# A graph network kernel: the wide squares of the statistics pass move to other places in ScalarE's program

**Trace summary.** How to read it: one execution, slowest core, us unless ns; L and a number is a source line. 1 busy time by engine, 2 the same in 40 slices (tenths; PEclk the granted TensorE clock), 3 DMA queues, 4 the chain that set the end, 5 groups by cost and what they waited for, 6 DMA issues and landing times.

```text
span 2304.2 us, 35023 instructions
## 1 busy us (share of the span) xinstructions
PE 1992.7 (86%) x12741; PEld 796.4 (35%) x12741; DVE 2118.4 (92%) x2647; ACT 2163.6 (94%) x2988; POOL 48.5 (2%) x50
## 2 busy tenths in 40 slices
PE   5777777999999999999999999998799999999986
PEld 4555553333333333333333333332122222222226
DVE  5888878999999999999999999999899999999976
ACT  5999986999999999999999999999799999999986
POOL 0000000000000000000000000000000000001000
PEclk8999998999999999999999999999899999999997
DMA  4111104444444444444444444444799999999972
GB/s 123 43 42 38 40 22 144 184 181 185 180 185 180 184 180 184 180 184 180 183 181 183 182 182 182 182 183 166 300 360 367 358 362 366 360 367 363 363 269 74
DMA packets 221281, 470.49 MB, mean 204 GB/s; under 512 B 52345, under 2 KB 143289, under 8 KB 196537
## 3 DMA queue, kind: packets, MB, share of 16 engines
q1 hardware_dynamic: 220048, 467.91, 54.8%
q10 hardware_dynamic: 1064, 0.36, 0.1%
HBM read 254.25 MB, written 213.91 MB: 203 GB/s over the span
## 4 chain that ended last, share of the span: by engine, by line
ACT 38%; DVE 29%; issue 22%; PE 9%; DMA 1%; SPq 0%; ACTq 0%; POOLq 0%; POOL 0%; DVEq 0%
DVE diff L1353 10%; ACT hcopy L625 8%; ACT habs L625 8%; ACT yt L630 8%; ACT diff L613 7%; DVE diff L1358 5%; DVE ring L1085 4%; PE banks L784 3%; ACT banks L635 2%; PE banks L794 2%; DVE ring L1103 2%; ACT diff L615 1%; PE banks L870 1%; DVE adjt L1370 1%; PE banks L779 1%
## 5 line engine op out<-in xcount | busy, mean ns | idle before, releaser
L870 PE MATMUL banks<-diff,w1t 128*64 128x512 f32 x5136 | 1205.1, 602 | 129.4 <-ACT hcopy L625 57.3
L1213 DVE TENSOR_TENSOR diff<-ring 128x2048 f32<-128x2048 f32 x352 | 802.7, 2288 | 42.5 <-PE banks L870 42.5
L870 PEld LDWEIGHTS banks<-diff,w1t 128*64 128x64 f32 x5136 | 346.2, 136 | 862.8 <-issue 788.3
L1227 DVE TENSOR_SCALAR diff<-diff 128x2048 int32<-128x2048 int32 x354 | 418.4, 1221 | 0.0
L1353 DVE TENSOR_TENSOR diff<-ring 128x2048 f32<-128x2048 f32 x128 | 294.9, 2304 | 3.5 <-PE banks L870 3.5
L613 ACT ACTIVATE diff<-banks 128x2048 f32<-128x2048 f32 x128 | 238.6, 1864 | 2.8 <-PE banks L885 2.8
L630 ACT ACTIVATE yt<-habs,par 128x2048 f32<-128x2048 f32 x96 | 192.5, 2006 | 3.1
L630 ACT ACTIVATE yt<-hcopy,par 128x2048 f32<-128x2048 f32 x96 | 192.5, 2005 | 3.1
L625 ACT ACTIVATE hcopy<-banks 128x1024 f32<-128x1024 f32 x192 | 193.8, 1018 | 0.6 <-PE banks L870 0.6
L625 ACT ACTIVATE habs<-banks 128x1024 f32<-128x1024 f32 x192 | 193.8, 1018 | 0.3 <-PE banks L870 0.3
L885 PE MATMUL banks<-pick,yt 32*128 32x256 f32 x2560 | 184.9, 403 | 1.0 <-ACT ring L596 1.0
(11 more groups left out here) (215 smaller groups left out, 1931.2 us busy)
## 6 DMA issues: line engine op xcount, KB each, us to landing
kept<-hcopy SPq DMA_DIRECT2D x192, 512.0 KB, 2.9
kept<-habs SPq DMA_DIRECT2D x192, 512.0 KB, 2.9
hcopy<-kept SPq DMA_DIRECT2D x78, 1024.0 KB, 7.0
diff<-kept SPq DMA_DIRECT2D x76, 1024.0 KB, 7.2
habs<-kept SPq DMA_DIRECT2D x38, 1024.0 KB, 7.1
yt<-xrows SPq DMA_DIRECT2D x512, 40.0 KB, 2.0
adjt<-in_adj_dram SPq DMA_DIRECT2D x32, 256.0 KB, 2.8
diff<-in_x_dram SPq DMA_DIRECT2D x32, 128.0 KB, 2.1
```

The lines of the kernel that those rows point to most:

```text
L870: last = nc.tensor.matmul(dst[half * O:(half + 1) * O, bank * BANK:(bank + 1) * BANK], w1t[:, :], src[:, m * BANK:(m + 1) * BANK], start=T ...
L1213: v.tensor_tensor(shaped(diff[:, c % ND, :]), xj, xi_, ALU.subtract).then_inc(sub_done, 1)
L1227: v.tensor_scalar(bits, bits, ABS_BITS, None, ALU.bitwise_and).then_inc(abs_dve, 1)
```

**Starting point.**

| | us |
|---|---|
| time, median of 3 runs (2307.31 to 2310.44) | 2309.84 |
| the profiled execution's own time | 2306.48 |
| its span | 2304.2 |
| busy in the span: TensorE matmul | 1992.7 |
| VectorE | 2118.4 |
| ScalarE | 2163.6 |
| L630, the wide squares, 192 instructions | 385.0 |
| L625, the copies, 384 instructions | 387.6 |

**Task.**

```python
D = jnp.abs(x[:, :, None, :] - x[:, None, :, :])     # x: 32 x 256 x 128, float32
h = jnp.einsum('bijc,oc->bijo', D, W1) + b1          # W1: 64 x 128
m = jnp.mean(h, axis=(0, 1, 2))
v = jnp.mean((h - m) ** 2, axis=(0, 1, 2))
h = (h - m) / jnp.sqrt(v + EPS) * g1 + be1
h = _leaky(h)
s = jnp.einsum('bijo,uo->biju', h, W2)[..., 0] + b2[0]
...
```

**Patch.** The wide square leaves `sum_h` and becomes `square_pair(m)`. The loop calls it after chunk 4, 7, 10, 12 and 14 for the pairs (1, 2), (4, 5), (7, 8), (10, 11) and (12, 13), and after chunk 1 of the next graph for the pair (14, 15). Before, it followed the second copy of its pair at once, so after chunks 2, 5, 8, 11, 13 and 15. The last pair of all is squared after the loop. The wait of each square counts the same copies as before.

```diff
+    SQUARE_AFTER = {4: (0, 0), 7: (1, 0), 10: (2, 0), 12: (3, 0), 14: (4, 0), 1: (5, 1)}
...
                     nc.scalar.activation(tokeep[n % KB], h, ACT.Identity, accum_out=column(ODDS + n)).then_inc(kept_copied, 1)
-                    if n % 2:
-                        both = hcopy if n % KB < 4 else habs
-                        src = both[:, n % 4 - 1:n % 4 + 1, :].rearrange("p q n -> p (q n)")
-                        act.wait_ge(kept_copied, n + 1)
-                        nc.scalar.activation(spare, src, ACT.Square, bias=par[:, 53:54],
-                                             accum_out=column(SQUARES + B * NR + n // 2)).then_inc(sq_kept, 1)
...
+            def square_pair(m):
+
+                both = hcopy if 2 * m % KB < 4 else habs
+                at = 2 * m % 4
+                src = both[:, at:at + 2, :].rearrange("p q n -> p (q n)")
+                act.wait_ge(kept_copied, 2 * m + 2)
+                nc.scalar.activation(spare, src, ACT.Square, bias=par[:, 53:54],
+                                     accum_out=column(SQUARES + B * NR + m)).then_inc(sq_kept, 1)
...
                     sum_h(b, j)
+                    if j in SQUARE_AFTER:
+                        pair, back = SQUARE_AFTER[j]
+                        if b >= back:
+                            square_pair((b - back) * NK // 2 + pair)
...
+            square_pair(B * NK // 2 - 1)
```

**Predicted.** The prediction took ScalarE to bound the statistics pass and summed 2309.8 - 29 (waits removed) + 2 (friction) = 2283 us, with a range of 2277 to 2300 us.

**Effect.** Run time went down by 1.2%.

The changed kernel took 2280.24 us (median of 4 runs, 2279.27 to 2281.8), against 2310.08 us for the kernel before on the same chip. The ratio is 0.9882, with a 95% interval from 0.987 to 0.9894.

What follows compares the result with a forecast made beforehand.

Steps and rivals of the forecast that it cites:

- ScalarE bounds the statistics pass: Statistics pass: ScalarE is busy 596.95 of 600 us, VectorE 579.70, TensorE 543.21; TensorE waits for ScalarE's copies, not the reverse.
- The wait is what counts, not the place: ScalarE, statistics pass: a square right behind its own copy waits for that copy's signal, 0.15 us per pair; the change removes this.
- The size, 192 times 0.15 us or 29 us: ScalarE's chain in the statistics pass: 192 pairs each save 0.15 us, 29 us in all, which should reach the end.
- VectorE as the next limit: Statistics pass: the shorter pass raises VectorE from 96.6% to about 98.9% busy, which could eat the saving; a little room remains.
- 2 us taken off for friction: Whole kernel: 2 us of the 29 us saving are given up for friction.
- The way to a slower kernel: Statistics pass: moved squares delay PSUM-freeing copies, VectorE's 0.33 us waits become ScalarE's; 35 us slower, 2344 us; chance of slower 0.06.

**Why the prediction was right.**

The main cause of the 29.8 us is a wait of ScalarE on its own last copy. Before, each of the 192 wide squares came right after the second copy that it read and started 1.15 us after that copy's start; an instruction that needn't wait starts 1.00 us after a copy. In the changed kernel a square does so after 0.99 to 1.01 us. Six squares a graph make 0.9 us, the time per graph fell from 38.38 to 37.50 us, and the pass in which the squares lie ended 27.1 us earlier. With the squares left at their new places and only this wait put back, the gain was gone (2305.39 us, against 2306.32 us for the kernel before on the same chip).

Point by point:

- ScalarE bounds the statistics pass: right. With six more waits of the same kind per graph 23 of 31 graphs grew by the full 0.85 us, and with none they shrank by 0.88 us. In the other eight graphs TensorE's clock fell and 1.21 us came on top.
- The wait is what counts, not the place: right. With the squares left at their old places, each taking the pair before its own, the kernel took 2281.66 us against 2306.32 us for the kernel before on the same chip. With the squares at their new places but made to wait for the copy right ahead, it took 2305.39 us.
- The size, 192 times 0.15 us or 29 us: right within 2 us. The trace gives 32 times 0.88 us, or 28 us, and 27.1 us at the end of the pass. That it comes so close is in part luck, for two misses cancel. In its first four measured graphs the changed kernel takes 37.38 us, 1.00 us less than before: 0.9 us from the six waits, and 0.1 us because the instruction behind each of the six squares starts 1.986 us after it and no longer 2.002 us (means). From the sixth measured graph on it takes 37.52 us. So the change takes away about 32 us and not 29 us, and about 4 us and not 2 us are lost again.
- VectorE as the next limit, from 96.6% to about 98.9% busy, and 2 us taken off for friction: the share was right (1148.93 us busy in the 1165 us from 400 to 1565 us, 98.6%), and no friction came from VectorE, whose waits for free buffers fell from 40.1 to 16.1 us in that stretch. The friction that came, 26 graphs at 0.14 us or 3.6 us, came mostly from TensorE, which the prediction took to be covered. The signals of ScalarE's copies came later from graph to graph, TensorE started its projections later by as much, and from the sixth graph on one copy per graph, the one behind the absolute value at L616, started 1.86 us after it instead of 1.76 us, right when TensorE's projection ended.
- The forecast was 2283 us, the measurement is 2280.24 us. The difference is no more than the medians of the kernel before differ between two chips (2310.08 and 2306.32 us).
- The way to a slower kernel, in which the later squares hold back the copies that free PSUM and VectorE's waits become ScalarE's: it didn't occur at that size. TensorE's 1.94 us projection fits under the square or absolute value between most neighbouring copies; what was left of it is the 0.14 us per graph just told.

The share of busy time had hidden the loss. It stood at 99.5% for ScalarE (596.95 of 600 us), so it seemed that only less work could help; but 2.3% of a graph's time was there to be had (0.88 of 38.38 us): the copy's record of 1.02 us and the reading of its sum right after, which ended 1.11 us after the copy's start (1046.09 to 1047.20), filled nearly all of the 1.15 us, although the next instruction could have started after 1.00 us. The Trainium skill, in Perfetto Trace Analysis, section "Optimizing Scalar/DVE Operations", has it that of an instruction's data-access overhead, as profiled, the write-acknowledgement half overlaps with the next instruction. By that rule a wait on the instruction right ahead loses the overlap, and the trace agrees in the direction: 1.15 us instead of 1.00 us. The copies here also keep a sum, and the square started 0.04 us after the reading of the sum had ended; no run left the sum out, so how the 0.15 us divides between the two isn't shown. The same page says in "Identifying the Most-Contended Engine" that for ScalarE occupancy is "also a fair measure of how close you are to roofline". Here it stood at 99.5% while 2.3% of a graph's time could be had without taking any work away, so it was fair to about two points, and this loss lay within them.

**What to carry to other kernels.**

On an engine that is always busy, compare the starts of its instructions, not its busy share: where a neighbour follows the same kind of instruction after 1.00 us in one place and after 1.15 us in another, the second one is held, and its waits in the source tell by whom (here by its own engine, and at 1.86 us instead of 1.76 us by TensorE). Put one independent instruction between producer and consumer, or let the consumer take data that is one step older; nothing else has to move. Check first that the other engines have room, the one that waits for this one's signals too: VectorE went to 98.6% busy here and TensorE already holds ScalarE once a graph, so a second gain of this size would probably not all reach the end (an expectation that no run tested).

**What the runs showed of the hardware.**

The recorded durations of ScalarE grew, those of the copies by 60% in the mean, with almost no loss of pace. With no wait on its own copy, the end of each record moved away from its start over the first few graphs: a copy took 1.02 us at 394 us, 1.17 us at 431 us, 1.36 us at 480 us and 1.66 us at 561 us, and then stayed between 1.64 and 1.75 us. With one wait on the copy right ahead put back per graph it stayed between 1.00 and 1.15 us, and with six at a mean of 1.01 or 1.02 us. The late end is not only in the record: TensorE, which needs the copy's signal, started 1.89 us after the copy's start in the changed kernel and 1.26 us after it in the kernel before. It cost nothing for the first graphs, in which it grew by 0.14 us a graph (the record of the absolute value at L616 was 1.92 us long at 403 us, 2.06 us at 440 us and 2.49 us at 553 us), because TensorE had slack. Then the slack was gone: in every graph ScalarE lost 0.14 us, 0.10 us of it at one copy that waited for TensorE, and the growth stopped in the graph in which this set in. That a hold takes back what a graph adds fits all the kernels, those with one or six waits a graph too, but is inferred; why the ends move at all stays open. The kernel with the squares at their old places and older data took 37.58 us a graph with copies of 1.05 us, so the growth is no part of the gain.

TensorE's clock fell in eight graphs of the kernel with twelve waits a graph, after TensorE had stood for 2.09 us: one such graph shows a granted clock of 0.72 for 6 us and a projection of 2.69 us in place of 1.94 us. It stood for as long in the neighbouring graph without a fall, so the stand alone doesn't decide it.
